# Shared expert of a MoE layer: the next chunk's first up block ahead of the down product, and the routing chain inside VectorE's waits

## The diff under test

Chunks are unrolled instead of looped. TensorE runs a chunk's blocks 1 to 5, then block 0 of the next chunk, then the down product. The split of x has two slots, so the next chunk's x is there in time; the splits for chunks 0 and 1 are made inside the last steps of attention. ScalarE takes silu of the next chunk's block 0 before the down product is done, and its rounding waits until the down product has read `h_hi`. The routing chain is cut into smaller parts, which VectorE runs between the multiply and the subtract of a block. `h_raw` and `silu_c` lie in another part of SBUF.

```diff
-        x_hi = sb("x_hi", [128, CC, CHN], F32R)
-        x_lo = sb("x_lo", [128, CC, CHN], F32R)
+        x_hi = sb("x_hi", [128, 2, CC, CHN], F32R)
+        x_lo = sb("x_lo", [128, 2, CC, CHN], F32R)
...
-        def each_chunk(eng, chunk, before_last=None):
-
-            chunk(0, True)
-            with eng.Fori(1, CHUNKS - 1) as c:
-                chunk(c, True)
-            if before_last:
-                before_last()
-            chunk(CHUNKS - 1, False)
+        def more_chunks(c, ahead=1):
+
+            return c + ahead < CHUNKS
...
# TensorE
-            def shared_chunk(c, more):
+            def shared_chunk(c):
                 if past(c, 0):
-                    for m in range(IC):
+                    for m in range(1, IC):
                         shared_up(c, m)
+                if more_chunks(c):
+                    shared_up(c + 1, 0)
                 shared_down(c)
                 if not past(c, 0):
                     count_tokens()
...
-            each_chunk(pe, shared_chunk, lambda: transpose_tile(0, 0))
+            for c in range(CHUNKS):
+                if not more_chunks(c):
+                    transpose_tile(0, 0)
+                shared_chunk(c)
# ScalarE
                 act.wait_ge(h_raw_ready, c * IC + m + 1)
+                if m == 0 and past(c, 0):
+                    act.wait_ge(down_ready, c * CHB)
                 act.activation(h_hi[:rows, m, :], h_raw[:rows, m % 2], ACT.Copy).then_inc(h_hi_ready, 1)
...
-                if u == PER - AHEAD - 4:
-                    split_x(0)
+                if u in (4, 6):
+                    split_x(u // 2 - 2)
...
-            prob_of_logits(2, KNOWN, B)
-
-            def shared_chunk(c, more):
+
+            def shared_chunk(c):
                 if past(c, 0):
-                    for m in range(IC):
+                    round_h(c, 0)
+                    for m in range(1, IC):
                         silu_of(c, m)
                         round_h(c, m)
-                if more:
-
-                    split_x(c + 1)
+                if more_chunks(c):
+                    silu_of(c + 1, 0)
+                if not past(c, 0):
+                    prob_of_logits(2, KNOWN, B)
+                if more_chunks(c, 2):
+
+                    split_x(c + 2)
# VectorE (weigh is cut into top_prob, weight_sum and scales)
...
-            shared_h(0, 3)
+            mult_h(0, 3)
+            top_prob(1, 0, KNOWN)
+            rest_of_h(0, 3)
             take_logits(last_b)
-            weigh(1, 0, KNOWN)
-            shared_h(0, 4)
-            shared_h(0, 5)
+            mult_h(0, 4)
+            weight_sum(0, KNOWN)
+            rest_of_h(0, 4)
+            mult_h(0, 5)
+            scales(0, KNOWN)
+            rest_of_h(0, 5)
...
             choose(KNOWN, B)
+            mult_h(1, 0)
             shared_acc(0, 0)
-            split_x(1)
-            weigh(2, KNOWN, B)
+            top_prob(2, KNOWN, B)
+            weight_sum(KNOWN, B)
+            scales(KNOWN, B)
+            split_x(2)
...
-                side, s = 1 - side, 2 * s
-                if m % 2:
-                    shared_h(1, m // 2)
...
+            rest_of_h(1, 0)
+            running_count(0)
+            mult_h(1, 1)
+            running_count(1)
+            rest_of_h(1, 1)
+            running_count(2)
+            mult_h(1, 2)
+            running_count(3)
+            rest_of_h(1, 2)
...
+            mult_h(1, 4)
+            over_tiles("before", start_row)
+            rest_of_h(1, 4)
+            mult_h(1, 5)
+            over_tiles("upto", end_tile)
+            rest_of_h(1, 5)
+            mult_h(2, 0)
             link(dve.tensor_tensor(ranks, upto, before, ALU.add))
             link(dve.tensor_tensor(ranks, ranks, count, ALU.subtract))
             link(dve.tensor_tensor(ranks, ranks, over_b(start_row), ALU.add))
             link(dve.tensor_tensor(ranks, ranks, onehot[:], ALU.mult))
-            shared_h(1, 4)
             link(dve.tensor_reduce(pos_f, ranks, AX.X, ALU.add))
             dve.tensor_copy(pos[:], pos_f).then_inc(pos_ready, 1)
-            shared_h(1, 5)
+            shared_acc(1, 0)
...
+            def shared_chunk(c):
+                rest_of_h(c, 0)
+                for m in range(1, IC):
+                    shared_h(c, m)
+                if more_chunks(c):
+                    mult_h(c + 1, 0)
                 for j in range(CHB):
                     shared_acc(c, j)
```

More of the change, by code:

```diff
@@ L148, in build @@
         wp_raw = sb("wp_raw", [128, PAIRS, C])
+        y_raw = sb("y_raw", [128, 2, 2, LKA])
         wq_sb = sb("wq_sb", [128, CC, HD])
-        y_raw = sb("y_raw", [128, 2, 2, LKA])
         ya_hi = sb("ya_hi", [128, 2, LKA], F32R)
@@ L171, in build @@
         sb("early_experts", [128, EARLY, WROW])
-        x_hi = sb("x_hi", [128, CC, CHN], F32R)
-        x_lo = sb("x_lo", [128, CC, CHN], F32R)
+        x_hi = sb("x_hi", [128, 2, CC, CHN], F32R)
+        x_lo = sb("x_lo", [128, 2, CC, CHN], F32R)
         h_hi = sb("h_hi", [128, IC, CHN], F32R)
         h_lo = sb("h_lo", [128, IC, CHN], F32R)
-        h_raw = sb("h_raw", [128, 2, CHN])
-        silu_c = sb("silu_c", [128, CHN])
         shared.close()
@@ L211, in build @@
         x1T = hT_flat[:, 2 * C:2 * C + CC * LQ].rearrange("p (k q) -> p k q", k=CC)
+        H_RAW = 2 * C + CC * LQ
+        h_raw = hT_flat[:, H_RAW:H_RAW + 2 * CHN].rearrange("p (i q) -> p i q", i=2)
+        silu_c = hT_flat[:, H_RAW + 2 * CHN:H_RAW + 3 * CHN]
         h_rt = hT_flat[:, 0:I]
@@ L749, in shared_up @@
                     for j, (w, xx, k) in enumerate(parts):
-                        last = pe.matmul(ps[:, bank + side, 0:CHN], w[:, k * W13 + lo:k * W13 + lo + 128], xx[:, k, :], start=j == 0, stop=j == len(parts) - 1)
+                        last = pe.matmul(ps[:, bank + side, 0:CHN], w[:, k * W13 + lo:k * W13 + lo + 128], xx[:, c % 2, k, :], start=j == 0, stop=j == len(parts) - 1)
                 last.then_inc(gu_in_psum, 1)
@@ L950, in split_x @@
             def split_x(c):
-                act.activation(x_hi[:], xnT[:, :, bass.ds(c * CHN, CHN)], ACT.Copy).then_inc(x_hi_ready, 1)
+                act.activation(x_hi[:, c % 2], xnT[:, :, c * CHN:c * CHN + CHN], ACT.Copy).then_inc(x_hi_ready, 1)
             def silu_of(c, m):
@@ L1018, in split_first @@
                     split_up(e, 0)
-            each_chunk(act, shared_chunk, split_first)
+            for c in range(CHUNKS):
+                if not more_chunks(c):
+                    split_first()
+                shared_chunk(c)
             used = tiles_in_use(act)
@@ L1216, in split_x @@
                 dve.wait_ge(x_hi_ready, c + 1)
-                dve.tensor_tensor(x_lo[:], xnT[:, :, bass.ds(c * CHN, CHN)], x_hi[:].bitcast(F32), ALU.subtract).then_inc(x_split, 1)
+                dve.tensor_tensor(x_lo[:, c % 2], xnT[:, :, c * CHN:c * CHN + CHN], x_hi[:, c % 2].bitcast(F32), ALU.subtract).then_inc(x_split, 1)
             def mult_h(c, m):
@@ L1262, in choose, with top_prob @@
                 dve.tensor_tensor(onehot[:, lo:hi], here, over_e(dmax), ALU.is_equal).then_inc(onehot_ready, 1)
-            def weigh(i, lo, hi):
+            def top_prob(i, lo, hi):
                 dve.wait_ge(prob_ready, i)
-                e, p, w = ex[:, lo:hi], prob[:, lo:hi], tw[:, lo:hi]
+                e, p = ex[:, lo:hi], prob[:, lo:hi]
                 link(dve.tensor_scalar(e, e, 1.0, None, ALU.add))
@@ L1270, in weigh, with weight_sum @@
                 link(dve.tensor_scalar(p, p, 1e-8, 1.0, ALU.max, ALU.min))
+            def weight_sum(lo, hi):
+                p, w = prob[:, lo:hi], tw[:, lo:hi]
                 link(dve.tensor_scalar(w, p, 0.5, 1e-8, ALU.add, ALU.add))
@@ L1273, in weigh, with scales @@
                 link(dve.reciprocal(w, w))
+            def scales(lo, hi):
+                p, w = prob[:, lo:hi], tw[:, lo:hi]
                 link(dve.tensor_scalar(cs[:, lo:hi], w, 0.5, None, ALU.mult))
@@ L1278, in after @@
             def after(it, u):
-                if u == PER - AHEAD - 4:
-                    split_x(0)
+                if u in (5, 7):
+                    split_x(u // 2 - 2)
                 if u == PER - AHEAD - 2:
@@ L1328, in _, with running_count @@
             link(dve.tensor_copy(cum[:, 0], count))
-            side, s = 0, 1
-            for m in range(4):
+            def running_count(m):
+                side, s = m % 2, 2 ** m
                 dve.tensor_copy(cum[:, 1 - side, 0:s, :], cum[:, side, 0:s, :])
                 link(dve.tensor_tensor(cum[:, 1 - side, s:B, :], cum[:, side, s:B, :], cum[:, side, 0:B - s, :], ALU.add))
-                side, s = 1 - side, 2 * s
-                if m % 2:
-                    shared_h(1, m // 2)
-            upto, ranks = cum[:, side], cum[:, 1 - side]
+            rest_of_h(1, 0)
[7 more added lines that the diff above has]
+            rest_of_h(1, 2)
+            upto, ranks = cum[:, 0], cum[:, 1]
```

(20 more changed lines are left out.)

## What the kernel has to compute

```python
x = x + xattn(layernorm(x), ctx_768, Wq, Wkv, Wproj, bproj)
h = layernorm(x)
swiglu = lambda h, w1, w2, w3: silu(h @ w1.T) * (h @ w3.T) @ w2.T   # 256 -> 704 -> 256
p, sel = top_1(sigmoid(clip(h @ router_w.T + routing_bias, -50, 50)))
w = clip(0.5 + p + 1e-8, 0.5, 2.0)
x = x + 0.5 / w * swiglu(h, sw1, sw2, sw3) + p / w * swiglu(h, ew1[sel], ew2[sel], ew3[sel])
```

## The kernel as it stood

| what | value |
|---|---|
| time, median of 3 runs | 855.51 us (855.22 to 855.84) |
| profiled execution | 856.86 us, span 855.1 us, mean granted clock 0.972 |
| TensorE matmul busy | 814.9 us (95%) |
| TensorE weight load busy | 689.2 us (81%) |
| VectorE busy | 477.9 us (56%) |
| ScalarE busy | 423.4 us (50%) |
| GpSimd busy | 443.9 us (52%) |
| chain that ended last | TensorE 83%, VectorE 8%, ScalarE 4%, DMA 2% |

### Profiler output for the unedited kernel

The page is one execution under the profiler, slowest core; times in us unless marked ns, Lnnn a source line. Parts: engine busy times, 40 slices in busy tenths (PEclk is TensorE's granted clock), DMA queues, the critical chain, the costliest instruction groups (busy, mean ns, idle before and its releaser), DMA issues.

```text
span 855.1 us, 17922 instructions
## 1 busy us (share of the span) xinstructions
PE 814.9 (95%) x6366; PEld 689.2 (81%) x6367; DVE 477.9 (56%) x1022; ACT 423.4 (50%) x1173; POOL 443.9 (52%) x533
## 2 busy tenths in 40 slices
PE   7899999999999999999999999999789998999994
PEld 5688888888888888888888888887688887788873
DVE  4485656655565655656556565556665453555552
ACT  4454545555554554555555455555452233466551
POOL 1457566565665656656565656654300710566663
PEclk9699999999999999999999999999889999899998
DMA  8810000000000000000000000000070311922111
GB/s 284 268 49 19 2 19 2 18 0 17 17 0 17 0 17 17 0 17 0 17 17 0 17 0 0 2 1 2 1 313 21 87 48 59 401 36 35 29 19 17
DMA packets 18520, 40.38 MB, mean 47 GB/s; under 512 B 2380, under 2 KB 13908, under 8 KB 17460
## 3 DMA queue, kind: packets, MB, share of 16 engines
q1 hardware_dynamic: 14946, 36.03, 12.4%
q0 software_dynamic: 3184, 3.30, 2.3%
q10 hardware_dynamic: 354, 0.58, 0.3%
HBM read 32.06 MB, written 8.16 MB: 47 GB/s over the span
## 4 chain that ended last, share of the span: by engine, by line
PE 83%; DVE 8%; ACT 4%; DMA 2%; issue 1%; POOL 1%; SPq 0%; POOLq 0%; DVEq 0%; ACTq 0%
PE ps L568 10%; PE ps L686 10%; PE ps L581 10%; PE ps L664 8%; PE ps L648 7%; PE ps L560 7%; PE ps L830 7%; PE ps L676 6%; PE ps L841 4%; PE ps L785 4%; PE ps L587 4%; PE ps L750 4%; DVE nmax L1133 1%; ACT probs L915 1%; PE ps L573 1%
## 5 line engine op out<-in xcount | busy, mean ns | idle before, releaser
L484 POOL TENSOR_TENSOR probs<-probs,rinv 100x722 f32<-100x722 f32 x128 | 178.2, 1392 | 141.6 <-DVE rinv L1138 141.6
L1133 DVE TENSOR_REDUCE nmax<-ps 100x2 f32<-100x722 f32 x128 | 116.1, 907 | 123.1 <-PE ps L648 122.9
L915 ACT ACTIVATE probs<-ps,nmax 100x361 f32<-100x361 f32 x256 | 142.3, 564 | 62.7 <-DVE nmax L1133 62.6
L884 ACT ACTIVATE v_sb<-ps 121x512 f32<-121x512 f32 x96 | 57.3, 598 | 182.2 <-PE ps L587 182.2
L686 PE MATMUL ps<-ident,probs 100*121 100x100 f32 x768 | 106.9, 275 | 0.9 <-POOL probs L484 0.9
L686 PEld LDWEIGHTS ps<-ident,probs 100*121 100x121 f32 x768 | 92.5, 186 | 9.6 <-POOL probs L484 1.2
L1149 DVE COPY pT<-ps 121x600 f32<-121x600 f32 x128 | 98.1, 766 | 0.5 <-PE ps L686 0.5
L469 POOL TENSOR_TENSOR q_hi<-q_raw,one 128x100 fp32r<-128x100 f32 x128 | 45.8, 358 | 100.3 <-ACT q_raw L879 100.2
L560 PEld LDWEIGHTS ps<-xnT,wq_sb 128*128 128x128 f32 x512 | 74.9, 193 | 17.3 <-DVE kT_lo L1105 7.0
L532 POOL TENSOR_TENSOR w_up_lo<-w_ex,w_up_hi 128x1408 fp32r<-128x1408 f32 x16 | 52.9, 3308 | 63.7 <-DMA out<-x_sb 30.4
L560 PE MATMUL ps<-xnT,wq_sb 128*128 (+1 forms) x512 | 78.3, 276 | 6.0 <-DVE kT_lo L1105 4.4
(11 more groups left out here) (173 smaller groups left out, 1951.2 us busy)
## 6 DMA issues: line engine op xcount, KB each, us to landing
w_ex<-experts SPq DMA_DIRECT2D x7, 2176.0 KB, 13.8
y_raw<-ylay SPq DMA_DIRECT2D x15, 364.0 KB, 3.1
xs_dram<-zeros SPq DMA_DIRECT2D x1, 2838.0 KB, 18.8
w_sh<-experts SPq DMA_DIRECT2D x1, 2176.0 KB, 9.3
xs<-xs_dram SPq DMA_DIRECT2D x16, 129.0 KB, 2.1
out<-x_sb SPq DMA_DIRECT2D x4, 400.0 KB
x_sb<-x SPq DMA_DIRECT2D x3, 400.0 KB
w_sh<-wkv SPq DMA_DIRECT2D x2, 512.0 KB, 8.2
```

The costliest lines, as they stand in the source:

```text
L484: pool.tensor_tensor(probs[:, buf, :, 0:LKV], probs[:, buf, :, 0:LKV], rinv[:, buf, :].unsqueeze(2).broadcast_to([LQ, 2, LKV]), ALU.mult). ...
L915: last = act.activation(probs[:, buf, h, 0:LKV], ps_s[:LQ, h, 0:LKV], ACT.Exp, bias=nmax[:, buf, h:h + 1], scale=1.0, accum_out=rsum[:, bu ...
L1133: dve.tensor_reduce(nmax[:, buf, :], ps_s[:LQ, :, 0:LKV], AX.X, ALU.max, negate=True).then_inc(nmax_ready, 1)
```

## On the chip

Faster: a run takes 1.2% less time than it did.

The kernel after takes 845.28 us (median of 4, 845.19 to 846.12), the kernel before 855.47 us beside it: a ratio of 0.988, 95% interval 0.987 to 0.990, so 10.2 us less. The profiled execution took 845.19 us, with a span of 843.4 us.

The account below looks back on a forecast made before the run. It took each chunk to be bound by TensorE plus the silu, multiply, round and subtract chain behind the last up block. 2.0 + 4.0 + 2.0 + 4.3 - 0.5 = 11.8 us less gave 843.7 us, range 840.5 to 848.0.

Parts of the forecast that it names:

- The bound: Shared expert: each chunk is bound by TensorE plus the silu, multiply, round and subtract chain behind its last up block.
- the last chunk's wait that was forecast to stay: Chunk 3 has no next block to put ahead of its down product, so it keeps its wait.
- the size of the idle time: TensorE's idle time before the rest of the down products: chunk 2 gains 2.0 us, chunk 1 4.0, chunk 0 about 2.0.
- The 2.0 us of chunk 0: Idle time that chunk 0 gains, about 2.0 us, as an estimate from chunk 2.
- The clock: Rest of the down products of chunks 0 and 1: 2.8 and 1.5 us go if the clock stays up, else 848.0 us.
- The charge of 0.5 us: 0.5 us lost to VectorE's later start in the last chunk and the x split moved into attention.
- The scatter: Token scatter and first load back, ahead of their use: slack of some 9 us shrinks to about 3 and should hold.
- The feared slower ending: Positions slip behind the next chunk's block, the scatter holds TensorE before the last chunk: about 858 us; slower 0.02.

## Afterwards

### Why the prediction held, and where its sum was too large

The prediction was 843.7 us, 11.8 us less, in a range of 840.5 to 848.0 us; measured were 845.28 us and 10.2 us less on one chip and 8.4 us less (846.72 against 855.15 us) on another.

**The main cause.** TensorE used to wait for VectorE's `h_lo` inside the down products, and behind such waits it ran on at half clock in two of the four chunks. From the second shared up block to the last `h_lo` matmul of the last down product the profiled kernel before takes 100.5 us and the kernel after 90.7 us, in each of its two profiles. (From the first up block it is 106.1 and 96.8 us, but the half clock behind attention's end takes a share of that block that differs between executions.) With filler matmuls in the waits of the old order, which keep TensorE busy and make no `h_lo` sooner, that part took 96.3 us: 4.2 of the 9.8 us are the clock. The other 5.6 us are waits. The routing chain spread over VectorE's waits, at full clock and without the look-ahead, brings it to 93.1 us (3.2 us), and the look-ahead to 90.7 us (2.4 us). In the other order the look-ahead alone brings it to 92.9 us (3.4 us) and the spreading the last 2.2 us. So both parts are needed, and they share about 1 us.

**The bound was named rightly.** It was said that the chain behind the last up block and the routing chain on VectorE hold the down product. The waits for `h_lo` were 7.2 us before and 1.2 us after, which is the last chunk's wait that was forecast to stay. The Trainium skill, Perfetto Trace Analysis, section Optimizing Scalar/DVE Operations, says that where ScalarE and VectorE aren't saturated but cause bubbles on other engines, breaking up instructions may let work complete sooner. The trace agrees in kind: VectorE was 56% busy and TensorE waited 7.2 us for it. What helped was breaking up a chain, not single instructions.

**The failed step is the size of the idle time.** The prediction took the 4.14 us between the up blocks of chunk 2 and the rest of its down product, took off 2.1 us for 15 down matmuls and called 2.0 us idle. But the 11.17 us of up work in the chain of waits are 60 matmuls, five blocks. The sixth, half a block of 6 matmuls, lies inside that gap: 6 x 11.17/60 = 1.1 us. The idle time in the timeline is 1.17 us. Over chunks 0 to 2 the prediction had 2.0 + 4.0 + 2.0 = 8.0 us of waits; the trace has (0.79 + 1.17) + (1.28 + 1.57) + 1.17 = 6.0 us. The count beside a chain piece (x60, where a chunk has 66) would have shown it. The 2.0 us of chunk 0 came out right by luck: they were borrowed from chunk 2, which idled once for 1.17 us, and chunk 0 idled twice.

The times of the chunks say the same. A chunk is read from the end of one down product to the end of the next, with each block 0 (2.2 us) counted to its own chunk and the 4.3 us of the clock taken off. Chunks 0, 1 and 2 then gained 1.9, 3.2 and 0.9 us, 6.0 us in all, where 2.0, 4.0 and 2.0 us were forecast.

**The clock was sized rightly for the execution that was profiled, and taken for too sure.** 10.81 and 9.43 us for the rest of two down products, against 7.97 us, gave 4.3 us, and with the fillers both took 7.97 us. But the drop does not come in every execution. With both reorderings undone in the kernel after, and the same waits of 0.79 and 1.18 us in chunk 0, the granted clock stayed at 1.00 where it was 0.50 in the profiled kernel before. Three profiles have waits for `h_lo` in chunks 0 and 1 and no fillers, and the clock fell in 4 of these 6 chunks; behind the waits of 1.2 us in chunks 2 and 3 it fell in none of the eight profiles. The kernel before spread over 5.1 us on a chip, and its median depends on how often the clock fell. The clock's two levels here are 1.2 GHz (0.50) and 2.4 GHz (1.00). The Trainium skill, TensorE: Matmul & The Clock Gate, section Loop structure matters more than you think, says that the loop nest decides whether matmuls stay warm, and its bad case waits for a DMA at each step. The trace agrees on the nest, but here waits of 0.8 to 1.6 us on VectorE were enough, in the executions where the clock fell, with no DMA waited for.

**The charge of 0.5 us was right for the last chunk, and it left a small wait out.** It was made for VectorE's later start in the last chunk and for the split of x moved into attention. The last chunk, which no longer runs its block 0 of 2.2 us, got only 1.8 us shorter, so it lost 0.5 us; 0.33 us of that is a wait for the PSUM bank, where VectorE comes late from the first sorted tile. The split shows no cost (below). What was put at nothing are waits of 0.2 us for the PSUM bank ahead of the next chunk's block in each of chunks 0 to 2. They are inside the gains of 1.9, 3.2 and 0.9 us. So 6.0 + 4.3 - 0.5 = 9.8 us, as the profiles have it from the second up block on. The waits alone would give less, 6.0 + 4.3 - 0.9 = 9.4 us; the idle numbers do not account for the rest.

**The scatter held.** It was forecast that some 9 us of slack ahead of the first sorted tile would shrink to about 3. The first load was issued at 686.6 and used at 697.4 before, 682.5 and 687.5 after; with 2.0 us at least for a load to land, 3.0 us are left. The feared slower ending, positions too late for TensorE, did not come.

**What stays open.** The medians differ by 10.2 us on one chip and 8.4 us on another, and the part from the second up block on by 9.8 us. The rest may go with the granted clock in the first 40 us of attention and with the drops, which differ between executions; no run separates these. The unrolled chunks, the two slots for x, the early split and the other SBUF places, without the two reorderings, gave 855.75 us against 855.97 us, no measurable difference; 0.9 us could still hide in that interval.

### What to carry to other kernels

Where one product waits in order for a chain on other engines, put an independent block of the next stage ahead of it, and run unrelated small work between two halves of that chain, not between its links. Take idle time from the timeline's own idle numbers; a gap between two pieces of the chain of waits still holds work of the waiting engine, and the counts of the pieces tell how much. A short wait costs twice where the clock falls behind it (here 6.0 us of waits and 4.3 us of clock), so price it both ways and give the clock's share as uncertain.

### What the runs showed of the hardware that was not expected

- The same wait is followed by half clock in one place and not in another. In one execution with the routing chain spread and no look-ahead, a wait of 1.25 us in chunk 1 was, and one of 1.18 us in chunk 0 was not. With the look-ahead and the routing chain packed, waits of 1.11 and 1.56 us were not either.
- 39 matmuls whose results are thrown away made the kernel 3.4 us faster (852.6 against 855.97 us); in the profile the clock stayed at 1.00 through the two down products.
- Two executions of one program had granted clocks of 1.00 and 0.67 from 20 to 40 us, and reached the first shared block at 611.9 and 615.1 us. The Trainium skill, TensorE: Matmul & The Clock Gate, section What's actually happening, says that the number of slow matmuls at a kernel's start varies between runs of the same kernel. The traces agree that it varies, with 3.2 us between these two, but not at the very start: the first 10 us ran at 1.00 in both.
